# Normalising sooner, and a centre product ahead of the statistics, in the first stage of an attention and convolution kernel

## The edit

Both calls of `normalise` inside GpSimd's second chunk stand two additions sooner: after the first and the second addition in place of the second and the fourth. The parts of y begin at tile 3 in place of tile 4. At tile 10, the one tile that has both, the centre product comes before the copy of the statistics; at tiles 13 and 15 it comes before the copy to `rs`, and everywhere before the evictions of transposed rows. The square of chunk 0 moves from tile 6 to 11, that of chunk 1 from 11 to 12, that of chunk 2 from 12 to 13. Nothing is computed differently.

```diff
--- before.py
+++ after.py
@@ -46,14 +46,14 @@
 
 CENTRE_AT = (5, 8, 10, 13, 15)
 LATE_CENTRE_AT = (0, 2)
-Y_AT = 4
+Y_AT = 3
 STATS_AT = 10
 INVERT_IN = 2
 ROOT_AT = 12
 SPREAD_AT = (13, 15)
 TURN_AT = {7: 0, 8: 1, 9: 2, 11: 3, 12: 4, 14: 5, 16: 6, 17: 7}
 LATE_TURN_AT = {0: 8, 1: 9, 2: 10, 3: 11, 4: 12}
-SQUARE_AT = {6: 0, 11: 1, 12: 2, 14: 3, 16: 4, 17: 5}
+SQUARE_AT = {11: 0, 12: 1, 13: 2, 14: 3, 16: 4, 17: 5}
 PROD_AT = {4: (0, 2), 5: (0, 3), 8: (0, 4), 9: (0, 5), 10: (0, 6), 11: (0, 7), 13: (1, 2), 14: (1, 3)}
 LATE_PROD_AT = {0: (1, 4), 1: (1, 5), 2: (1, 6), 3: (1, 7)}
 QUAD = 32
@@ -653,8 +653,8 @@
 
                 def first(n, i, odd, half, idx):
                     chunk(n, i, 0)
-                    chunk(n, i, 1, {} if i == NB - 1 else {1: lambda: normalise(n + 1, 1 - odd, 0),
-                                                            3: lambda: normalise(n + 1, 1 - odd, 1)})
+                    chunk(n, i, 1, {} if i == NB - 1 else {0: lambda: normalise(n + 1, 1 - odd, 0),
+                                                            1: lambda: normalise(n + 1, 1 - odd, 1)})
 
                 blocks(pool, b, 2, first)
 
@@ -791,6 +791,8 @@
                     more = i != NB - 1
                     for t in range(U_TILES):
                         evict_u(n, t, i)
+                        if t in CENTRE_AT:
+                            centre(n, CENTRE_AT.index(t), i, odd)
                         if t == STATS_AT and more:
                             copy_stats(n + 1)
                         if t in SPREAD_AT and more:
@@ -801,8 +803,6 @@
                             evict_turned(n - 2, before(i, 2), LATE_TURN_AT[t])
                         if t == ROOT_AT and more:
                             root(n + 1)
-                        if t in CENTRE_AT:
-                            centre(n, CENTRE_AT.index(t), i, odd)
                         if t in LATE_CENTRE_AT and i != 0:
                             centre(n - 1, len(CENTRE_AT) + LATE_CENTRE_AT.index(t), before(i, 1), 1 - odd)
                         if t in PROD_AT:
```

## The computation

```python
# x: (4, 384, 128, 128) float32
x = x + L0(group_norm(x))      # layer 0, below
x = x + L1(group_norm(x))      # layer 1: gated depthwise 7x7

def L0(x):
    x_norm = layernorm_over_channels(x, ln1_w, ln1_b)
    q, k, v = (depthwise3x3(conv1x1(x_norm, w), dw) for w, dw in (...))
    q, k = q / norm(q), k / norm(k)            # per channel, over all pixels
    attn = softmax(q @ k.T * scale)            # 8 heads, 48 x 48 each
    return layernorm_over_channels(attn @ v, ln2_w, ln2_b)
```

## Baseline

| | |
|---|---|
| time, median of 3 | 8895.66 us |
| profiled execution, its time | 8909.9 us |
| profiled execution, span | 8908.1 us |
| TensorE busy, its weight loads | 7843.2 us (88%), 4082.0 us (46%) |
| VectorE busy | 7938.0 us (89%) |
| ScalarE busy | 5643.3 us (63%) |
| GpSimd busy | 3928.6 us (44%) |
| granted TensorE clock, mean | 0.933 |

### Profiler output for the unedited kernel

How to read it: one execution, slowest core, us unless ns; L and a number is a source line. 1 busy time by engine, 2 the same in 40 slices (tenths; PEclk the granted TensorE clock), 3 DMA queues, 4 the chain that set the end, 5 groups by cost and what they waited for, 6 DMA issues and landing times.

```text
span 8908.1 us, 125207 instructions
## 1 busy us (share of the span) xinstructions
PE 7843.2 (88%) x35840; PEld 4082.0 (46%) x35840; DVE 7938.0 (89%) x8369; ACT 5643.3 (63%) x9499; POOL 3928.6 (44%) x1549
## 2 busy tenths in 40 slices
PE   4888888888988797888879888888886999999999
PEld 2444544445554443554444445455442444444444
DVE  5999997889999797999988799999787999999999
ACT  2777774367777544777763477777436666666666
POOL 3888880078888305888860288888100000000000
PEclk7999998899999898999989899999897999999999
DMA  3111106701111392111118501110451333333333
GB/s 153 41 43 43 43 29 222 250 38 43 38 40 43 115 310 79 39 40 43 43 58 266 177 38 43 43 40 36 153 201 38 94 100 98 94 95 101 96 94 94
DMA packets 656276, 813.56 MB, mean 91 GB/s; under 512 B 25038, under 2 KB 420302, under 8 KB 654293
## 3 DMA queue, kind: packets, MB, share of 16 engines
q1 hardware_dynamic: 655964, 810.11, 27.8%
HBM read 508.02 MB, written 301.99 MB: 91 GB/s over the span
## 4 chain that ended last, share of the span: by engine, by line
PE 40%; issue 25%; POOL 23%; ACT 7%; DVE 4%; POOLq 0%; ACTq 0%; DVEq 0%; DMA 0%; SPq 0%
PE ps L1211 13%; POOL arena L644 9%; POOL arena L638 7%; PE ps L989 7%; PE ps L1214 7%; PE ps L1217 4%; POOL arena L627 4%; PE ps L971 3%; PE ps L1115 3%; POOL arena L615 2%; ACT arena L750 2%; ACT arena L692 2%; ACT ps L739 1%; DVE ps L1306 1%; PE ps L1002 1%
## 5 line engine op out<-in xcount | busy, mean ns | idle before, releaser
L1306 DVE SCALAR_TENSOR_TENSOR ps<-arena,dw,ps 128x1024 f32<-128x1024 f32 (+1 forms) x3136 | 3818.3, 1274 | 461.9 <-ACT ps L739 438.8
L989 PE MATMUL ps<-arena 128*128 128x512 f32 x6912 | 3269.4, 615 | 270.3 <-POOL arena L615 257.1
L644 POOL TENSOR_TENSOR arena<-arena 128x1024 f32<-128x1024 f32 (+1 forms) x1024 | 2403.3, 2347 | 913.2 <-ACT arena L750 854.9
L989 PEld LDWEIGHTS ps<-arena 128*128 128x128 f32 x6912 | 1290.9, 197 | 1592.5 <-issue 1492.3
L1211 PE MATMUL ps<-arena 128*128 128x512 f16 x5376 | 1232.8, 380 | 14.5 <-ACT arena L933 14.5
L728 ACT ACTIVATE arena<-ps,bias_u 128x512 f32<-128x512 f32 x1152 | 783.4, 680 | 589.8 <-PE ps L989 583.8
L1115 PE MATMUL ps<-arena 128*128 128x512 f32 x2304 | 1053.4, 603 | 5.5 <-ACT arena L861 5.5
L926 ACT ACTIVATE arena<-arena 128x128 f32<-128x128 f32 x1536 | 633.6, 484 | 662.1 <-issue 649.7
L615 POOL TENSOR_TENSOR arena<-arena 128x1536 f32<-128x1536 f32 x128 | 439.8, 3437 | 1389.9 <-ACT arena L709 1389.9
L750 ACT ACTIVATE arena<-arena,dw 128x1024 f32<-128x1024 f32 (+1 forms) x768 | 872.6, 1137 | 173.1 <-POOL arena L644 173.1
L1211 PEld LDWEIGHTS ps<-arena 128*128 128x128 f16 x5376 | 521.9, 97 | 790.6 <-issue 221.8
(11 more groups left out here) (178 smaller groups left out, 9314.6 us busy)
## 6 DMA issues: line engine op xcount, KB each, us to landing
arena<-in_x SPq DMA_DIRECT2D x224, 768.0 KB, 5.7
arena<-in_x SPq DMA_DIRECT2D x64, 1536.0 KB, 6.5
arena<-v_scratch SPq DMA_DIRECT2D x128, 768.0 KB, 6.5
x_scratch<-arena SPq DMA_DIRECT2D x128, 768.0 KB, 4.5
arena<-x_scratch SPq DMA_DIRECT2D x384, 256.0 KB, 4.2
out<-arena SPq DMA_DIRECT2D x384, 256.0 KB, 3.0
v_scratch<-arena SPq DMA_DIRECT2D x180, 512.0 KB, 2.6
arena<-in_x SPq DMA_DIRECT2D x12, 2048.0 KB, 7.2
```

Of the source, the lines that this page charges most:

```text
L644: nc.gpsimd.tensor_tensor(acc, acc, part, ALU.add).then_inc(pool_step, 1)
L989: ins = mm(ps[:, 4 + t % 2, :], wc[:, k, P * m:P * (m + 1)], xin[:, odd, k, TILE * j:TILE * (j + 1)], start=(k == 0), stop=(k == G - 1))
L1306: V.scalar_tensor_tensor(out=dst if last else acc, in0=ubuf[:, m, r0 + dy:r1 + dy, dx:dx + W], scalar=dw[:, m, 3 * dy + dx:3 * dy + dx + 1 ...
```

## On the chip

The kernel now needs 3.1% less time.

The changed kernel takes 8619.65 us (median, 8618.68 to 8619.96); the kernel before, run beside it, 8894.99 us. The ratio is 0.969, with a 95% interval of 0.9673 to 0.9707: 275.3 us less, inside the predicted range and 10 us from the predicted 8630.

What follows compares the result with a forecast made beforehand. VectorE, idle at ScalarE's centre products, was taken as nearest its limit: 64 blocks x 4.2 us = 269 us off 8895.7 gives 8627 us. Predicted 8630 us, range 8580 to 8715.

Steps and rivals of the forecast that it cites:

- What bounds the block: First stage: VectorE, busy 69.84 of 75.5 us, nearest its limit; its 438.8 us idle before the taps waits for centre products.
- The floor: VectorE's own work per block: below some 70 us a block, VectorE alone forbids more gain.
- The 4.36 us wait at the centre product: Every block: VectorE idles 4.36 us as the statistics' copy precedes ScalarE's centre product; goes nearly whole.
- How much sooner: With y a tile sooner, the statistics, their copy and the product behind it come some 3 to 4 us sooner.
- GpSimd's ring: From GpSimd through TensorE and back: falls well below VectorE's, the normalised halves each passing two additions, 4.80 us.
- The sum: Of 438.8 us, 334 are 5.2 a block; 4.2 taken over 64 blocks, 269 us off 8895.7, gives 8627 us.
- the prediction's 105 us: VectorE's idle time at the heads of the four images, about 105 of 438.8 us, which stays.
- The halves in their new places: Second row of factors copied at 1025.2, GpSimd wants it at about 1031.4, so it doesn't wait there.
- The square on a busier tile: On ScalarE: a square moves to a busier tile, off the path; nothing is added.
- The way to the other side: ScalarE, held at a centre product by VectorE's earlier chunk, evicts tiles later; block grows 0.5 us, 8928 us; chance 0.03.

## Review

### Why the prediction was right in its time and only in part in its reason

The main cause of the measured gain is that rings of waits between the engines, and not VectorE's work, set the length of a block, and that the change shortens them: one through GpSimd, TensorE and ScalarE took 75.47 us a turn, a second one through VectorE's taps and GpSimd 74.33 once the first was shortened, where VectorE needs only 70. The largest single part is that ScalarE makes y one tile sooner, since y lies on both rings. That alone took 8897.2 us to 8708.5; the whole change took 8895.0 to 8619.7. The other parts are no small thing, though: the centre product and the halves together, with y in its old place, took 206.7 us off. The last column of the table is against the kernel before as it was run beside each, which took 8893.7 to 8903.0 us.

| on the kernel before | time, us | less by, us |
|---|---|---|
| centre product in front of the copies, alone | 8865.0 | 28.7 |
| both normalised halves two additions sooner, alone | 8808.7 | 94.2 |
| y one tile sooner, alone | 8708.5 | 188.7 |
| the three squares later, alone | 8896.4 | 0.9, no difference within its interval |
| y sooner and squares later | 8700.4 | 202.6 |
| centre product and halves | 8687.0 | 206.7 |
| centre product, y and squares | 8663.1 | 230.7 |
| halves, y and squares | 8637.3 | 256.5 |
| all | 8619.7 | 275.3 |

- **What bounds the block.** The prediction took VectorE as nearest to its limit and its idle time at the centre products as the thing to win. The floor was right: after the change 42 of 58 blocks take 70.3 us or less, one of them 69.97 with VectorE busy for 69.69. What held the block above the floor was wrong. It was the ring normalised half, convolution tile, products, additions, y, statistics, product, additions, next normalised half, 75.47 us in the chain of waits of the kernel before, and VectorE was not on it.
- **The 4.36 us wait at the centre product.** The prediction said that ScalarE's copy of the statistics, standing in front of the centre product, holds VectorE there, and it counted this wait nearly whole as time won. With the product alone moved in front of the copy, the wait at that place is gone, and the kernel took 8865.0 us, only 0.45 us a block less: VectorE waited 388.9 us in all in place of 438.8, now 3.55 and 1.26 us at other centre products of the block. This is the step that failed: the gap of a busy engine was counted as time to be won, while it only told that the engine was early.
- **How much sooner.** The statistics, their copy and the centre product behind it were said to come 3 to 4 us sooner. Counted from the start of GpSimd's four additions just before (994.29 us before, 1017.81 after), the statistics start 2.1 us sooner, their copy 3.4 and the centre product 4.8: about right.
- **The two rings.** That GpSimd's ring ends below VectorE's was said, and held (TensorE's wait for the normalised halves fell from 257.1 to 13.8 us), but it was treated as something that came along and not as the gain. Beside it is a second ring, through the centre product, VectorE's taps, a freed chunk, GpSimd's additions and y. With the halves sooner alone it takes over at 74.33 us and the kernel stops at 8808.7; with the centre product as well it took 8687.0, and the gain over the kernel before beside it grew from 94.2 to 206.7 us, by 112.5, where the same edit on the kernel before gave 28.7. Of the three parts only the sooner y takes much off both rings, and near VectorE's floor little is paid: with all else in place the centre product brings 17.6 us, the halves 43.4, y and squares 67.4.
- **The sum.** 64 blocks at 4.2 us, 269 us, against 275.3 measured, 4.3 a block. VectorE's waits at centre products fell by 248.9 us, 3.9 a block, so the term was a little too large for what it named. The waits of 26.3 us at the heads of the four images, the prediction's 105 us, stayed as said. The saved waits and the saved time agree because VectorE is full in most blocks at the end. The floor alone does not give the total: 75.5 less 70.0 us over 64 blocks would be 352 us. What is missing lies mostly in the 16 blocks that still take 72.4 to 75.2 us, which the prediction did not have. So it is partly luck that the size of one wait, 4.36 us, came so near the 4.3 us a block that were won by shortening rings down to a floor.
- **The halves in their new places.** The factors were said to be there before GpSimd wants them. After the change the first normalising starts at 1042.15 us, right behind the addition of 1039.83 us and 2.37 us, and the second at 1050.83, right behind that of 1048.50 and 2.36 us: no wait.
- **The square on a busier tile.** Said to be off the path; the squares moved alone took 8896.4 us against 8897.2, no difference.
- **The way to the other side.** ScalarE, held at a centre product by an earlier chunk of VectorE's, was said to be able to delay the tiles and lengthen the block. The wait is there, 428.7 us after for 249.7 before, and TensorE's wait for ScalarE's evictions in front of the tiles grew from 11.7 to 51.0 us, but the blocks are shorter all the same.

The Trainium skill, "Perfetto Trace Analysis", section "Optimization Strategy", says to find the gaps between the slices of the engine to be optimized and what it waits for there, and to make those dependencies start sooner or end faster. Followed back by one step only, VectorE's gap leads here to the centre product behind the copy of the statistics, and that edit by itself brought 28.7 of 275.3 us; the gap had to be followed round to where the chain closes.

TensorE is also quicker, with the same 35840 matmuls: busy 7843.2 us before, 7693.9 after. In the kernel before it stood 4.34 us ahead of the statistics, and the 96 matmuls then took 4.49 us at a mean granted clock of 0.63, partly at 1.2 GHz and partly at 2.4; after the change it stood 1.68 us and they took 2.83 us at 1.00, all at 2.4 GHz. The granted clock in the two stretches, before and after (the stretch, its length, busy time of TensorE's matmuls, its weight loads, VectorE, ScalarE and GpSimd, then the granted clock, the share of the DMA engines and GB/s):

```profile
1002.20:1006.80 4.60, 4.56 (x97) 4.36 (x98) 1.78 (x2) 0.87 (x2) 1.77 (x1) 0.63 0.00 0
```

```profile
1023.60:1026.50 2.90, 2.84 (x97) 2.65 (x97) 2.90 (x3) 2.44 (x4) 2.82 (x2) 1.00 0.00 0
```

The statistics are on both rings, so that a part of what the sooner y saves is this: a stand shortened in front of work that runs slower behind a long stand. The Trainium skill, "TensorE: Matmul & The Clock Gate", section "What's actually happening", has TensorE's clock at half rate by default and at full rate when it has been busy; the trace agrees, 0.63 after the long stand and 1.00 after the short one. All statistics of the kernel together took 287.6 us before and 214.4 with only y sooner, 73.2 us less; how much of the 188.7 us this is was not measured apart.

What stays open: 16 blocks, four in each image, still take 72.4 to 75.2 us. In each of them ScalarE stands for 4.2 to 5.4 us in front of a small copy (L724), in 15 of the 16 for nothing that the profile shows (74.7 us in all), and VectorE's next centre product then comes late. One of them, ScalarE and then VectorE:

```profile
987.12 0.42 ACT L724 ACTIVATE arena<-arena 128x256 f32<-128x256 f32 x1 [5.13 <-issue]
```

```profile
989.64 6.06 DVE L1306 SCALAR_TENSOR_TENSOR ps<-arena,dw,ps 128x1024 f32<-128x1024 f32 x5 [3.58 <-ACT ps L739]
```

The 16 waits of VectorE behind these stands, 2.7 to 5.5 us each, come to some 64 of the 189.9 us that are left, and most of the rest is the four heads. The kernel before has 16 such stands too (78.4 us), and its blocks with one are not longer than the others. What the stands come from was not tried.

### What to carry to other kernels

A wait on the fullest engine tells that it is early, not what made it wait; follow the chain of waits once round a whole block and write down the ring that closes, and then the next longest. Shorten first what lies on all rings (here the producer of y), and expect an edit that cuts one ring to pay only down to the next: here one turn took 75.47 us, and the next ring 74.33 once the first was cut. The full engine's busy time per block bounds the total; for the parts it says nothing, and two edits worth 94 and 29 us alone can be worth 207 together.

### What was not expected of the hardware

The same 96 small matmuls took 4.49 us after a stand of 4.34 us and 2.83 us after one of 1.68 us. Over the kernel before, sets behind a stand of 4.2 to 4.6 us took 4.05 to 5.35 us; after the change, all sets behind one of 1.6 to 1.7 us took 2.83. A tile of the convolution behind a wait for the normalised half did the same: 4.54 us for 6 matmuls at 1039.68 us in the kernel before, in a stretch with a granted clock of 0.63, where others took 2.58. A stand of TensorE in front of work that others wait for thus costs more than its own length: for the statistics 4.49 less 2.83, 1.66 us on top of the 4.34.
